# Flamingo block: the projection behind the products for the maxima, the keys spread by VectorE

### What does this kernel compute?

```python
def _L0_xattn_ref(values, keys, queries, mask, w_out, b_out):
    ...
    energy = jnp.einsum('nqhd,nkhd->nhqk', q, k)
    energy = jnp.where(mask == 0, jnp.float32(-1e+20), energy)
    attn = jax.nn.softmax(energy / math.sqrt(EMBED), axis=3)
    out = jnp.einsum('nhql,nlhd->nqhd', attn, v).reshape(N, q_len, HEADS * HEAD_DIM)
    return out @ w_out.T + b_out
def _L0_ffn_ref(x, fast_b, w_fc, w_proj, u, v, gate):
    ...
    h = _bitlinear(x, w_fc) + gate * (x @ v.T @ fast_b.T @ u.T)
    r = jnp.maximum(h, 0.0)
    return _bitlinear(r * r, w_proj)
x = x + jnp.tanh(g_xattn[0]) * _L0_xattn_ref(ctx_1024, ctx_1024, _layernorm(x, axis=-1), mask_1x1xSxS2_ik0, L0_xattn_w_out, L0_xattn_b_out)
x = x + jnp.tanh(g_ffn[0]) * _L0_ffn_ref(_layernorm(x, axis=-1), L0_ffn_fast_b, L0_ffn_w_fc, L0_ffn_w_proj, L0_ffn_u, L0_ffn_v, L0_ffn_gate)
```

### What was edited?

The projection's product moves behind the second, third and fourth products of its step, and its result goes into the last 128 columns of pS[0] while there are batches left (into pAV, as before, in the last three steps). The value products no longer wait for the addition that reads the projection, but for those last batches; instead the first product of the next step waits for it, since it writes pS[0]. VectorE takes the maxima in the order 0, 2, 1, 3, where it was 0, 2, 3, 1, and adds the projection behind the last of them instead of behind the first. The keys are spread over the heads by one VectorE product at the end of the step, instead of four ScalarE copies with a scale; their transposes move behind the values and denominators. The rounding of the keys to bf16 moves on ScalarE from ahead of the exponentials to behind the queries.

```diff
-MAX_PLACE = {0: 1, 2: 2, 3: 3, 1: 4}
+MAX_PLACE = {0: 1, 2: 2, 1: 3, 3: 4}
...
-        pProj = pAV[:, 2 * SQ:3 * SQ]
+        def proj(i):
+            return pS[0][:, BANK - SQ:BANK] if i < B else pAV[:, 2 * SQ:3 * SQ]
... ScalarE
-            def expanded_keys(n):
...
-                for v in range(GH):
-                    last = nc.scalar.activation(
-                        KX[n % 2][:].rearrange("p (m v k) -> p m v k", v=GH, k=KJ)[:, :, v],
-                        pT[:, 0:TG * SKP].rearrange("p (m k) -> p m k", k=KJ), ACT.Copy, scale=headk[:, v:v + 1])
...
             def step(i):
-                if i > 0 and keys_of(i - 1) is not None:
-                    rounded_keys(keys_of(i - 1))
...
                 for b in q_of(i):
                     queries(b)
-                if keys_of(i) is not None:
-                    expanded_keys(keys_of(i))
+                if i > 0 and keys_of(i - 1) is not None:
+                    rounded_keys(keys_of(i - 1))
... VectorE
                 if batch(i):
                     maxima(i, 0)
-                if batch(i - PROJECT_LATE):
-                    b = i - PROJECT_LATE
-                    dve.wait_ge(s_xb, b + 1)
-                    dve.wait_ge(s_proj, b + 1)
-                    nc.vector.tensor_tensor(X[:, b], pProj, X[:, b], ALU.add).then_inc(s_x1, 1)
...
                     maxima(i, 2)
...
-                    maxima(i, 3)
+                    maxima(i, 1)
                 for b in stats_of(i):
                     aggregate(b)
+                if batch(i - PROJECT_LATE):
+                    dve.wait_ge(s_proj, i - PROJECT_LATE + 1)
                 if batch(i):
-                    maxima(i, 1)
+                    maxima(i, 3)
+                if batch(i - PROJECT_LATE):
+                    b = i - PROJECT_LATE
+                    dve.wait_ge(s_xb, b + 1)
+                    nc.vector.tensor_tensor(X[:, b], proj(i), X[:, b], ALU.add).then_inc(s_x1, 1)
...
+                if keys_of(i) is not None:
+                    expanded_keys(keys_of(i))
... TensorE
                 if g == 0 and b > 0:
                     pe.wait_ge(s_smax, GROUPS * (b - 1) + MAX_PLACE[3])
+                    wait(pe, s_x1, b - PROJECT_LATE)
... values
-                wait(pe, s_x1, b)
+                if b + VALUES_LATE >= B:
+                    pe.wait_ge(s_x1, b)
... step
+                if batch(i):
+                    scores(i, 2)
+                    scores(i, 1)
+                    scores(i, 3)
                 if batch(i - PROJECT_LATE):
...
-                    nc.tensor.matmul(pProj, on[:], woT[:], start=True, stop=True).then_inc(s_proj, 1)
-                if batch(i):
-                    scores(i, 2)
-                    scores(i, 1)
-                    scores(i, 3)
+                    nc.tensor.matmul(proj(i), on[:], woT[:], start=True, stop=True).then_inc(s_proj, 1)
...
-                if keys_of(i) is not None:
-                    pe.wait_ge(s_smax, GROUPS * i + MAX_PLACE[2])
-                    transposed_keys(keys_of(i))
                 if batch(i - VALUES_LATE):
                     values(i - VALUES_LATE)
                     denominators(i - VALUES_LATE)
...
+                if keys_of(i) is not None:
+                    transposed_keys(keys_of(i))
```

More of the change, by code:

```diff
@@ L532, in transposed_queries @@
                 nc.scalar.activation(QT[n % 2][:].rearrange("p t q -> p (t q)"), bank, ACT.Copy).then_inc(s_QT, 1)
-            def expanded_keys(n):
-                act.wait_ge(s_TC, n + 1)
-                wait(act, s_ST, HALVES * TG * (n - 1))
-                for v in range(GH):
-                    last = nc.scalar.activation(
-                        KX[n % 2][:].rearrange("p (m v k) -> p m v k", v=GH, k=KJ)[:, :, v],
-                        pT[:, 0:TG * SKP].rearrange("p (m k) -> p m k", k=KJ), ACT.Copy, scale=headk[:, v:v + 1])
-                last.then_inc(s_KX, 1)
             def rounded_keys(n):
@@ L1119, in step @@
                     denominators(i - VALUES_LATE)
-                if batch(i) and (i in SMALL_STEPS + (TURN_FC, TURN_PROJ) or queries_of(i) is not None):
+                if batch(i) and (i in SMALL_STEPS + (TURN_FC, TURN_PROJ) or keys_of(i) is not None
+                                 or queries_of(i) is not None):
                     pe.wait_ge(s_smax, GROUPS * i + MAX_PLACE[2])
+                if keys_of(i) is not None:
+                    transposed_keys(keys_of(i))
                 if queries_of(i) is not None:
@@ L1184, in _ @@
                     pe.wait_ge(s_smax, GROUPS * B)
+                    pe.wait_ge(s_x1, B - PROJECT_LATE)
                     group_transposes(0, pS[0][:])
```

### What does the profiler show before the change?

How to read it: one execution, slowest core, us unless ns; L and a number is a source line. 1 busy time by engine, 2 the same in 40 slices (tenths; PEclk the granted TensorE clock), 3 DMA queues, 4 the chain that set the end, 5 groups by cost and what they waited for, 6 DMA issues and landing times.

```text
span 221.1 us, 7952 instructions
## 1 busy us (share of the span) xinstructions
PE 203.3 (92%) x3008; PEld 141.4 (64%) x3008; DVE 170.3 (77%) x494; ACT 125.7 (57%) x237; POOL 130.7 (59%) x207
## 2 busy tenths in 40 slices
PE   7779999998998999999999999788899999999994
PEld 2335666676666756767767667556476687678764
DVE  4887598897887878898887877985698768776652
ACT  1676558868858856876896874354235225523540
POOL 7696799589579659799989867845401110111000
PEclk9975799999999999999999999999999999999999
DMA  6986936451246346310210210000001101110111
GB/s 153 180 166 122 251 95 144 109 148 40 68 132 131 97 105 127 75 40 3 55 32 0 59 29 4 3 3 0 3 1 50 45 4 47 47 34 13 47 47 47
DMA packets 25313, 15.25 MB, mean 69 GB/s; under 512 B 3135, under 2 KB 23712, under 8 KB 25280
## 3 DMA queue, kind: packets, MB, share of 16 engines
q1 hardware_dynamic: 23520, 14.32, 27.3%
q10 hardware_dynamic: 1152, 0.25, 0.7%
q0 software_dynamic: 608, 0.23, 0.6%
HBM read 9.54 MB, written 2.10 MB: 53 GB/s over the span
## 4 chain that ended last, share of the span: by engine, by line
PE 68%; DVE 14%; ACT 7%; issue 4%; DMA 3%; SPq 2%; DVEq 0%; ACTq 0%
PE pAV L1156 12%; PE pAV L1075 12%; PE pAV L1083 6%; PE pST L1148 6%; PE pS L1148 5%; PE pST L1052 5%; DVE rden L793 4%; ACT PT L563 3%; DVE nmax L762 3%; DMA X<-in_x_dram 3%; PE pAV L1106 3%; PE pST L1047 2%; PE pS L1036 2%; PE pT L976 2%; DVE X L773 2%
## 5 line engine op out<-in xcount | busy, mean ns | idle before, releaser
L432 POOL TENSOR_TENSOR PT<-PT 104x256 f32<-104x256 f32 x64 | 46.8, 732 | 24.5 <-ACT PT L563 24.5
L563 ACT ACTIVATE PT<-pST 104x768 f32<-104x768 f32 x64 | 48.5, 814 | 13.5 <-PE pST L1061 13.5
L762 DVE TENSOR_REDUCE nmax<-pS 128x4 bf16<-128x312 f32 x96 | 43.9, 468 | 2.8 <-PE pS L1033 2.8
L793 DVE RECIPROCAL rden<-pAV 128x128 f32<-128x128 f32 x32 | 30.6, 958 | 13.6 <-PE pAV L1083 12.6
L445 POOL TENSOR_TENSOR vx<-CV,headv 104x384 f32<-104x384 f32 x32 | 32.5, 1017 | 2.9 <-issue 2.9
L1075 PE MATMUL pAV<-PT,vx 104*32 104x128 f32 x768 | 27.6, 276 | 4.2 <-DVE X L773 1.1
L507 POOL TENSOR_TENSOR frstd<-fveps,minus_half 128x4 f32<-128x4 f32 x6 | 6.0, 1008 | 38.6 <-DVE fveps L810 38.6
L1156 PE MATMUL pAV<-w2T,r 128*128 128x128 f32 x240 | 28.3, 275 | 0.1
L1156 PEld LDWEIGHTS pAV<-w2T,r 128*128 128x128 f32 x240 | 27.6, 192 | 0.8 <-issue 0.8
L1052 PE MATMUL pST<-QT,KX 32*104 32x128 f32 x768 | 27.6, 276 | 0.0
L638 ACT ACTIVATE r<-pS 128x512 f32<-128x512 f32 x16 | 9.6, 597 | 30.8 <-PE pS L1148 30.8
(11 more groups left out here) (154 smaller groups left out, 353.8 us busy)
## 6 DMA issues: line engine op xcount, KB each, us to landing
CV<-in_ctx_dram SPq DMA_DIRECT2D x24, 104.0 KB
KM<-KXb SPq DMA_DIRECT2D x28, 78.0 KB, 2.3
out_dram<-X SPq DMA_DIRECT2D x7, 256.0 KB, 2.3
CV<-in_ctx_dram SPq DMA_DIRECT2D x12, 100.0 KB
QM<-QTb SPq DMA_DIRECT2D x28, 32.0 KB, 1.9
CV<-in_ctx_dram SPq DMA_DIRECT2D x16, 52.0 KB
C<-in_ctx_dram SPq DMA_DIRECT2D x1, 616.0 KB
X<-in_x_dram SPq DMA_DIRECT2D x2, 256.0 KB, 4.1
```

The source lines that it names most:

```text
L432: nc.gpsimd.tensor_tensor(PT2[b % 2][:, pair], PT[b % 2][:, pair, 0], PT[b % 2][:, pair, 1], ALU.add).then_inc(s_PT2, 1)
L563: nc.scalar.activation(PT[b % 2][:, pair].rearrange("r g j q -> r g (j q)"), st[0:JR, pair, 0:NJ * SQ], ACT.Exp, scale=float(D) ** -0.5).t ...
L762: nc.vector.tensor_reduce(nmax[b % 2][:, g, 0:GH], pMaxima[g][:, 0:GK].rearrange("p (j v k) -> p v j k", j=NJ, k=KJ), AX.XY, ALU.max, nega ...
L793: nc.vector.reciprocal(rden[:], pAV[:, SQ:2 * SQ]).then_inc(s_rden, 1)
```

### How fast was the old version?

| | |
|---|---|
| Median of 3 runs | 221.68 us (221.57 to 225.34) |
| Profiled execution | 223.21 us, span 221.1 us |
| TensorE products busy | 203.3 us (92%) |
| VectorE busy | 170.3 us (77%) |
| ScalarE busy | 125.7 us (57%) |
| GpSimd busy | 130.7 us (59%) |
| Spread of the keys, ScalarE (L538) | 28 instructions, median 526 ns |
| Between 20 and 150 us: VectorE's addition waits for the projection | 6.6 us |
| Between 20 and 150 us: the reciprocal waits for the denominators | 9.2 us |

### What was expected?

The prediction took a ring of waits between TensorE and VectorE as the bound. Costs of 9.8 and 1.2 us, less 7 x 0.6 and some 20 x 0.18, gave 3.2, less about 1: 224.0 us, range 218 to 229.

### What happened to the run time?

The kernel now needs 2.1% more time.

The change makes the kernel 2.1% slower: the ratio to the kernel before is 1.0213, 95% interval 1.0146 to 1.0280, which on its 222.13 us (median of 6 runs) is 4.7 us (3.2 to 6.2). That it is slower is clear; whether by more than 2% is not. The median of the change's own six runs, 230.81 us (226.82 to 231.65), stands higher because TensorE's mean granted clock was 0.948 to 0.955 in four of them, the profiled one (231.15 us, span 229.0 us) among them; the ratio is that of the other two, 226.82 and 226.99 us at 0.970.

What follows compares the result with a forecast made beforehand.

Steps and rivals of the forecast that it cites:

- The cost of the spread: VectorE's 1.46 us product between quotient and next first maximum adds about 1.4 us to the ring, seven times: 9.8 us.
- The transposes behind the denominators: Key transposes no longer stand ahead of the value products on TensorE: 0.6 us back, seven times.
- The freed value products: Value products on TensorE no longer wait for the addition of the projection: 0.18 us gained a lap, some 20 laps.
- eight laps with pieces of the weights: Projection already done there before the change; fourth product and projection now cost about 0.15 us more than the addition: 1.2 us.
- ScalarE has slack here: Around the change the ring runs between TensorE and VectorE, and ScalarE has slack; no size given.
- The other side, 214 us: TensorE runs ahead, 25 laps return 15 us, key transposes 4, against 11 of cost; faster by over 2%: chance 0.16.
- The sum: Whole kernel: 9.8 + 1.2 - 7 x 0.6 - some 20 x 0.18 = 3.2 us, less about 1 us.
- laps counted too harshly: About 1 us taken off the summed 3.2 us of loss, for laps whose cost was counted too high.

### Why the prediction held in direction, and which of its steps missed

**Main cause, shown.** The change is 2.1% slower (4.7 us on 222.13 us) above all because the spread of the keys, 1.45 us on VectorE, now stands in the ring that paces the attention steps: reciprocal, quotient, first maximum, value products, denominators, next reciprocal. A lap of this ring runs from one reciprocal to the next; the spread falls into the laps behind the key steps, the one step in four in which keys are transposed. On ScalarE it took four instructions of 0.53 us, and these laps were 3.73 us; with VectorE's product they are 4.95 us (5.88 us the first, where a fill of the queries' tile follows the spread), and TensorE waits 1.04 us in each for the bank that the product reads. Six such laps cost 8.07 us more; the other laps give 5.47 us back. With only half of each spread made, these laps fell to 4.30 us, by the 0.65 us taken off the product, and the kernel to 0.997 of the time before. With the move of the projection alone it was 0.996, with the move of the keys alone 1.020.

**What the two parts do to each other: not in the prediction.** It added their prices. Over the 30 laps the projection's move alone saves 1.19 us, the keys' move alone costs 1.30 us, and both together cost 2.60 us: beside the moved keys, the projection's move costs 1.30 us.

**The cost of the spread: right for a lap, one lap too many.** It was put at about 1.4 us in each of seven laps, 9.8 us. It is 1.37 us against a lap of 3.58 us, the length of such a lap with the projection moved and the keys left alone; with the projection left in its old place it is 1.01 us (4.74 against 3.73). Only six laps have it, and in all they rose by 8.46 us against the projection moved alone (22.15 to 30.61), so the term was 1.3 us too large: with the first spread, in step 0, put back on ScalarE, no gain showed (228.04 and 228.39 us against 228.43 us at the same mean clock).

**The transposes behind the denominators: right.** Expected were 0.6 us back in each of seven key laps; the six key laps lost 4.08 us, 0.68 each (0.86 each with the keys moved alone).

**The freed value products: too much.** The step said that the value products, no longer behind the addition, gain 0.18 us in some 20 laps, 3.6 us, and that eight laps with pieces of the weights lose 0.15 us each, 1.2 us: 2.4 us in all. Plain laps did go from 3.73 to 3.58 us, but only four are plain, and the 18 laps that are neither key laps nor behind them together lost only 1.39 us. With 0.39 us in the laps behind the key steps that makes 1.78 us. Where VectorE comes late to the first maximum, the old order had the projection done already; the new one puts the fourth product and the projection behind that maximum. The change's 4.95 us behind a key step, against 4.74 us with the keys moved alone, shows this price, in laps for which the prediction did not count it. Three of the 18 laps show it too: they rose by 0.19 to 0.21 us, and by as much with the projection moved alone.

**"ScalarE has slack here": not in every lap.** With the projection moved alone and ScalarE's list left as it was, TensorE waited up to 0.5 us for the queries in five laps, and the gain was 1 us instead of the 2.5 expected. So ScalarE's shorter list seems of use in the change; its worth was not measured by itself.

**The other side, 214 us: it did not come.** For that, laps without keys had to lose both waits, 0.26 us ahead of the addition and 0.33 us ahead of the reciprocal. The addition's wait is gone, but the reciprocal's is still there, 0.44 to 0.47 us around 125 to 134 us: VectorE, freed from the one wait, meets the other.

**The sum: near, in part by luck.** Forecast were 3.2 us, less 1 us for laps counted too harshly. Measured were 2.60 us at full clock: 8.46 of cost, less 4.08 for the transposes and 1.78 for the freed value products. The cost was put 1.3 us too high and the last gain 0.6 us too high, and these errors offset each other.

**The term that was missing: the clock.** The laps give 2.60 us, but the time grew by 4.7 us (3.2 to 6.2). In a second trace of the change, which was level with the kernel before up to the reciprocal of step 3, though at a higher clock until then, 1.27 us came from two laps in which the clock fell to about half, behind a stretch of 4 us in which TensorE was busy for 2.07 us. The forecast, 224.0 us or 2.3 us more than before, counted none of that. With it the trace is 3.86 us longer than that of the kernel before, which lies within the interval. Whether the change brings such falls about stays open.

### What carries over to other kernels?

Before work moves from a loaded engine to another, look for the ring that paces the loop, and ask whether the new place is on it: four instructions on ScalarE off the ring cost less than one faster product on VectorE in it. Two parts of a change that each look like relief should be measured apart and together: here the projection's move gained 1 us on the kernel before, and its laps cost 1.30 us beside the moved keys. Summing laps by kind, from one instruction's starts, shows both signs where the total shows one.

### What did the runs show of the hardware?

The granted clock is a term of its own in a kernel of this length. The change ran in 226.82 and 226.99 us with a mean clock of 0.970, and in 230.75 to 231.15 us in three executions with 0.948. Of its two traces, the one in which the lower clock lasted to 39 us reached the reciprocal of step 3 at 38.19 us, the other at 32.83 us. At the upper end it matters less: the kernel before took 221.63 and 222.31 us in two executions with a mean clock of 1.0, and 222.43 to 223.53 us in nine with 0.977, on one chip; on another 222.64 us with 1.0, and 222.53 and 222.79 us with 0.977. In the change's first trace the lower clock lasted from about 15 to 39 us although the profile shows TensorE busy in nearly all of it (columns as above):

```profile
14.00:20.00 6.00, 5.59 (x46) 2.89 (x47) 5.91 (x14) 2.78 (x6) 5.87 (x12) 0.60 0.81 153
20.00:26.00 6.00, 6.00 (x46) 3.17 (x45) 4.11 (x15) 3.30 (x6) 3.16 (x5) 0.50 0.74 202
26.00:32.00 6.00, 6.00 (x72) 3.81 (x75) 3.83 (x12) 1.34 (x5) 3.44 (x8) 0.50 0.59 153
32.00:40.00 8.00, 8.00 (x99) 4.59 (x96) 3.54 (x11) 2.17 (x4) 4.51 (x9) 0.56 0.59 128
```

In the kernel before it was back at full by about 25 us, behind 11.50 of 12 us busy from 14 to 26 us. A difference of 1 to 2 us between two such kernels is therefore read from laps at equal clock, and only then from the times.
